# Order of the opening loads, and the chunks of the last layer's experts

## The diff under test

All four token chunks are loaded before the key rows, query rows and the late weights. The issuer now takes the opening loads in the order of `LOADS`, whatever their priority; the estimated landing times and the issue time that the scheduler uses for them are new. The last layer's output tiles are projected and put through the experts in chunks of two, one and one tiles, where it was two and two. All orders come out of `plan()` anew.

```diff
-DONE = {0: [(0, 2), (2, 2), (4, 2), (6, 2)], 1: [(0, 2), (2, 2), (4, 2), (6, 2)], 2: [(0, 2), (2, 2)]}
+DONE = {0: [(0, 2), (2, 2), (4, 2), (6, 2)], 1: [(0, 2), (2, 2), (4, 2), (6, 2)], 2: [(0, 2), (2, 1), (3, 1)]}
...
-LOADS = ["x0", "vectors", "w_early"] + [f"x{c}" for c in range(1, len(PREP[0]))] + ["heads", "keys00", "keys01", "rows00",
-         "rows01", "w_late", "keys10", "keys11", "rows10", "rows11"]
+LOADS = ["x0", "w_early", "vectors", "heads"] + [f"x{c}" for c in range(1, len(PREP[0]))] + [
+    "keys00", "rows00", "keys01", "rows01", "w_late", "keys10", "rows10", "keys11", "rows11"]
...
-LANDING = {("load", "x0"): 3.5, ("load", "x1"): 4.0, ("load", "x2"): 4.5, ("load", "x3"): 5.0, ("load", "w_early"): 4.0, ("load", "heads"): 4.0,
-           ("load", "keys00"): 7.0, ("load", "keys01"): 7.0, ("load", "rows00"): 7.0, ("load", "rows01"): 7.0,
-           ("load", "w_late"): 15.0, ("load", "keys10"): 12.0, ("load", "keys11"): 12.0, ("load", "rows10"): 12.0,
-           ("load", "rows11"): 12.0, ("p_store",): 2.4, ("stack",): 2.5}
+LANDING = {("load", "x0"): 2.0, ("load", "w_early"): 3.5, ("load", "vectors"): 3.0, ("load", "heads"): 3.0,
+           ("load", "x1"): 3.0, ("load", "x2"): 3.5, ("load", "x3"): 4.0, ("load", "keys00"): 5.0, ("load", "rows00"): 6.0,
+           ("load", "keys01"): 7.0, ("load", "rows01"): 8.0, ("load", "w_late"): 18.0, ("load", "keys10"): 20.0,
+           ("load", "rows10"): 21.0, ("load", "keys11"): 22.0, ("load", "rows11"): 23.0, ("p_store",): 2.4, ("stack",): 2.5}
...
-    for name in LOADS:
-        step(("load", name), ("d", ISSUE_US, []))
+    for i, name in enumerate(LOADS):
+        step(("load", name), ("d", 0.5, []))
...
+            if e == "d" and any(o[1][0] == "load" for o in can):
+                can = [("d", ("load", next(n for n in LOADS if ("d", ("load", n)) in can)))]
             op = max(can, key=lambda o: way[o] - RELUCTANCE * other[o] - SWITCH_RELUCTANCE * turns[o])
```

## The computation

```python
x = x + 0.5 * ffn(layernorm(x));  x = x + attn(layernorm(x));  x = x + 0.5 * ffn(layernorm(x))

def attn(x):                    # 16 heads of 8, keys and values repeated from 4 heads
    a = softmax(q @ k.T * 8**-0.5 + slopes * (key_pos - query_pos))
    return (a @ v) @ Wo
def ffn(x):
    h = rms(x, n1_w); q, k = rms(heads(h @ wq.T), qn_w), rms(heads(h @ wk.T), kn_w); v = heads(h @ wv.T)
    ao = (softmax(causal(q @ k.T * 8**-0.5)) @ v) @ wo.T; ao[..., :32] = 0
    x = x + ao; xf = rms(x, n2_w); wts = top-2 softmax weights of xf @ gate_w.T, over 4 experts
    o0 = gelu(xf @ e0_up.T) @ e0_down.T
    o1 = (silu(xf @ e1_w1.T) * (xf @ e1_w2.T)) @ e1_down.T
    o2 = gelu(gelu(gelu(xf @ e2_l1.T) @ e2_l2.T) @ e2_l3.T) @ e2_l4.T
    o3 = gelu(gelu(xf @ e3_down.T) @ e3_up.T) @ e3_out.T
    moe = sum of wts[e] * o_e; moe[..., :32] = 0
    return x + moe
```

## Baseline

| what | value |
| --- | --- |
| time, median of 3 (lowest, highest) | 636.27 us (633.98, 640.53) |
| the profiled execution: its time / span of the slowest core | 633.7 us / 632.0 us |
| spans of the eight cores | 626.4 to 632.0 us |
| PE busy | 575.3 us (91%) |
| DVE / ACT / POOL busy | 456.1 (72%) / 405.1 (64%) / 145.4 us (23%) |
| chain that ended last, by engine | PE 71%, DVE 13%, DMA 7%, ACT 4% |

### Its profile

How to read it: one execution, slowest core, us unless ns; L and a number is a source line. 1 busy time by engine, 2 the same in 40 slices (tenths; PEclk the granted TensorE clock), 3 DMA queues, 4 the chain that set the end, 5 groups by cost and what they waited for, 6 DMA issues and landing times.

```text
span 632.0 us, 12666 instructions; the slowest of 8 cores (626.4 to 632.0 us)
## 1 busy us (share of the span) xinstructions
PE 575.3 (91%) x4816; PEld 279.2 (44%) x4816; DVE 456.1 (72%) x1131; ACT 405.1 (64%) x740; POOL 145.4 (23%) x403
## 2 busy tenths in 40 slices
PE   4279999999999999899988999999999999999865
PEld 3266444444544545434322222343444445656554
DVE  2337799976968658959759998989884667587243
ACT  2224657779578683375764777678888868667621
POOL 5425432211231320400301001120231234311110
PEclk9999999999999999789998899999999989999969
DMA  8842310000030030110110000000220111100000
GB/s 146 216 136 75 93 53 3 4 2 2 2 93 10 6 98 2 51 50 2 52 51 2 2 2 2 3 2 27 70 77 2 43 37 40 41 2 2 12 0 8
DMA packets 26061, 23.99 MB, mean 38 GB/s; under 512 B 5712, under 2 KB 23408, under 8 KB 25712
## 3 DMA queue, kind: packets, MB, share of 16 engines
q1 hardware_dynamic: 26000, 23.18, 14.1%
HBM read 13.84 MB, written 8.91 MB: 36 GB/s over the span
## 4 chain that ended last, share of the span: by engine, by line
PE 71%; DVE 13%; DMA 7%; ACT 4%; SPq 2%; POOL 1%; issue 1%; POOLq 0%; DVEq 0%
PE PS L896 18%; PE PS L875 18%; DVE NM L1144 10%; PE PS L999 10%; PE PS L852 10%; PE PS L832 4%; DMA QS<-scratch_parts 3%; PE PS L855 3%; DMA X<-x 3%; PE PS L1008 2%; PE PS L919 2%; ACT EXPS L1027 2%; PE PS L865 1%; SPq L1531 1%; PE PS L939 1%
## 5 line engine op out<-in xcount | busy, mean ns | idle before, releaser
L1027 ACT ACTIVATE EXPS<-PS 128x512 f32<-128x512 f32 x496 | 280.9, 600 | 112.1 <-PE PS L875 106.8
L1144 DVE TENSOR_REDUCE NM<-PS 128x1 f32<-128x512 f32 (+1 forms) x544 | 315.5, 635 | 46.7 <-PE PS L855 25.6
L875 PE MATMUL PS<-QS,KS 64*128 64x256 bf16 (+2 forms) x992 | 191.4, 279 | 6.7 <-DVE NM L1144 4.3
L852 PE MATMUL PS<-KS,QS 64*128 64x512 bf16 (+1 forms) x544 | 156.5, 382 | 7.1 <-DMA QS<-scratch_parts 5.2
L896 PE MATMUL PS<-EXPS,V 128*32 128x256 f32 (+2 forms) x1984 | 158.9, 397 | 1.0 <-ACT EXPS L1027 1.0
L875 PEld LDWEIGHTS PS<-QS,KS 64*128 64x128 bf16 x992 | 61.4, 95 | 148.5 <-issue 60.3
L999 PE MATMUL PS<-HID,W 128*128 128x256 f32 x228 | 72.7, 438 | 5.2 <-ACT HID L1112 4.0
L896 PEld LDWEIGHTS PS<-EXPS,V 128*32 128x32 f32 x1984 | 40.5, 109 | 48.6 <-issue 35.1
L852 PEld LDWEIGHTS PS<-KS,QS 64*128 64x128 bf16 x544 | 43.6, 97 | 39.9 <-DVE NM L1144 13.1
L1417 POOL TENSOR_SCALAR_AFFINE_SELECT EXPS<-EXPS 128x512 f32<-128x512 f32 x48 | 30.4, 636 | 131.2 <-ACT EXPS L1027 126.1
L999 PEld LDWEIGHTS PS<-HID,W 128*128 128x128 f32 x228 | 41.3, 205 | 23.4 <-issue 8.6
(11 more groups left out here) (116 smaller groups left out, 469.1 us busy)
## 6 DMA issues: line engine op xcount, KB each, us to landing
KS<-scratch_parts SPq DMA_DIRECT2D x24, 192.0 KB
scratch_parts<-PARTS SPq DMA_DIRECT2D x20, 192.0 KB, 2.3
QS<-scratch_parts SPq DMA_DIRECT2D x16, 192.0 KB
scratch_parts<-PARTS SPq DMA_DIRECT2D x20, 128.0 KB, 2.1
W<-weights SPq DMA_DIRECT2D x1, 2050.0 KB, 16.5
scratch_parts<-PARTS SPq DMA_DIRECT2D x24, 64.0 KB, 1.7
KS<-key_rows SPq DMA_DIRECT2D x4, 256.0 KB, 13.3
QS<-query_rows SPq DMA_DIRECT2D x4, 256.0 KB, 15.4
```

Source lines behind the costliest of these rows:

```text
L852: last = pe.matmul(to[:, 0:hi - lo], head_of_stack(QS, g, l, j, a, 1), head_of_stack(KS, g, l, j, lo // P, (hi - lo) // P), start=True, st ...
L875: last = pe.matmul(to[:, k * n * P:(k + 1) * n * P], head_of_stack(KS, g, l, j + k, kt, 1), head_of_stack(QS, g, l, j + k, lo, n), start=T ...
L1027: act.activation(exps(l, u, g, kt)[:, j:j + many, :], ring_bank(s, many * n).rearrange("p (j n) -> p j n", j=many), ACT.Exp).then_inc(sm[" ...
L1144: dve.tensor_reduce(NM[:, i % 2, (lo - k0 * P) // BANK, a - a0, j:j + 1], ring_bank(s, hi - lo), AXX, ALU.max, negate=True).then_inc(sm["v ...
```

## Expected

The prediction took two serial chains, at head and tail, to bound the kernel, with TensorE nearly always busy between. From 636.3 us it took 6 (head) and 3.5 (split, net), for 626.5 us, range 619 to 634.

## On the chip

Run time went up by 3.7%.

The changed kernel took 657.62 us (median of 4; 653.72 to 661.41) against 635.12 us before: a ratio of 1.037, 95% interval 1.025 to 1.050. It is slower, and the forecast was faster. The times are medians of all runs, while the ratios leave out the runs lengthened by a slower state of a die: of the kernel with the late loads held back two runs are left (659.63 and 667.62 us), of the one with Tanh one (643.17 us), so that one is read from its trace, core by core at equal clock.

The account below looks back on a forecast made before the run.

Parts of the forecast that it names:

- the price of the third tile's experts inside the attention: Last layer's attention, TensorE full: the moved tile's work costs about 7 us at full clock, table loads and buffers somewhat more.
- VectorE's wait for the last tokens: Head: sums end at 14.18 us, VectorE waits until 23.24; with tokens early the root runs up to 9.6 us sooner.
- the share that arrives: Head: of up to 9.6 us at the root, 6 us, between 4 and 9, reach the first score matmul.
- this queue: Head: other loads keep transfers busy until about 25 us; first stores of split parts, issued near 18, queue behind them.
- TensorE has no free time there: Attention stretch ahead of the tail: TensorE is busy 30.00 of 30.00 us, so work moved there costs time.
- the tail's chain: From last evacuation to end: one tile instead of two about halves matmuls, gelus and copies, 11 us in all.
- The way named as the strongest to end slower: Stores queue, head gives nothing; split costs 7 us and some 8 extra, returns 7 of 11 at the tail: 644 us.

## Review

### Why the forecast of a faster kernel was wrong

The forecast was 626.5 us (its terms, 636.3 - 6 - 3.5, make 626.8), and the kernel took 657.6. The main cause is the split of the last layer's experts, not the loads. With the split alone the kernel took 654.7 us (1.030 times before); with the loads alone 638.3 (1.005). The step that failed most is the price of the third tile's experts inside the attention: put at about 7 us and somewhat more, it was 23.

**The head.** The prediction said that VectorE's wait for the last tokens delays the first chunk's root, and that removing it brings the first score matmul 6 us forward. The wait went and the root ran 7.2 us earlier (23.93 to 16.77), but the first score matmul came 2.2 us later (40.53 to 42.77). The step that failed is the share that arrives: the first stores of split parts, issued at 20 instead of 27 us, landed only about 33, behind the 2050 KB of late weights and the rows of the second buffer. With those loads issued after the first read back, stores to read back took 5.2 us instead of 13.4 and the first score matmul came 9.4 us earlier, though the queue then struck the second chunk and the kernel as a whole took 668.7 us (1.045 times before). The prediction named this queue and priced it at a third of the gain; it took all of it. The Trainium skill, page "DMA: Bandwidth & Descriptors", section "Queues, rings and completion order", says that each DMA engine consumes the descriptors of an issuer's ring in order. By that rule a store starts behind the loads that were issued ahead of it, and the trace agrees: stores issued from 20.06 us on, behind loads issued by 8.8, let the read back start at 33.45.

**The added work in the attention.** The prediction put about 7 us, and somewhat more for tables and buffers, on laying the third tile's experts into the attention. From the 401st exponential to the last evacuation the kernel took 105.4 us before and 128.6 with the split: 23 us. The clock's part is a measured price times a measured time; the others are estimates at equal clock, and the last is what remains:

- about 8 us: the clock. Low time in this stretch rose from 3.4 to 23.9 us on most cores. Two cores of one kernel that differ in it by 13.7 us differ by 5.4, 0.39 us each, so 20.5 us more cost about 8; other pairs of cores give 0.31 to 0.45, so 6 to 9. This term was missing from the sum.
- about 8 us: the expert matmuls, the term that the prediction had at 7. With them emptied the stretch was no shorter (128.4 us) but held 44.4 us at half clock instead of 25.6; at 0.4 us each the 19 us more hide some 8 us of removed work.
- about 3 us: switching between the tables of exp and gelu. With the gelus as Tanh the usual core took 123.8 us with 20.5 low, where the split's 128 with 23.9 low comes to 126.5 to 127.
- about 4 us that remain: the third tile's projection and turns, and TensorE's waits. Not tested alone.

Of the whole, the clock is the largest piece not foreseen. The prediction argued that TensorE has no free time there (right: 30.00 of 30.00 us busy) and priced the added work at full clock. But new work also reorders the old: VectorE was then full (4.97 of 5 us) and TensorE stood still for 1.35 us, waiting for its maxima (busy 3.50 of 5), and the granted clock fell from 1.00 to 0.50 on all eight cores at 570 to 579 us, where it had stayed at 1.00. With the third tile held back until all attention was done the attention was as before (105.2 us), and neither this pause nor the fall came. Every core of the four kernels that run the third tile's work in the attention has both, pause and fall within 3 us. That the pause brings the fall is still argued from their place: no run took it away alone, and before, six of eight cores passed pauses of 0.5 to 1.3 us at 541 to 546 us without a fall. The Trainium skill, page "TensorE: Matmul & The Clock Gate", section "HAM oscillation — how this bites in real kernels", counts the penalty as half of the throttled time. Here it was less, 0.31 to 0.45 us for each; that a part of the stretch does not wait for TensorE would explain it, and no run shows it.

**The tail.** The prediction halved the tail's chain from two tiles to one: 11 us back. It gave 4.8 (33.3 to 28.5 us). The expert up matmuls on the chain went from 5.85 + 3.56 + 1.98 = 11.4 to 2.78 + 3.34 + 2.06 = 8.2 us, and the down matmuls from 3.80 to 3.72 for half the number: their instructions took 426 instead of 276 ns, since the clock in the last 15 us was 0.50 where it had been 0.96. And the router came onto the path. Before, its exponential needed no table load (606.46 us) and its small VectorE steps ended at 612.41, beside the table load for the first gelu. Now the third tile's last gelu stands ahead of it, so that it waits for a table load of 1.28 us, and TensorE waits for load and steps, 640.56 to 644.37, 3.8 us. Half of a chain's size is not half of its time.

**The net.** 3.2 us at the start, plus 23.0, less 4.8, make 21.4 us; the medians of the timed runs differ by 22.5. The way named as the strongest to end slower, 644 us, had the right parts (stores in the queue, extra cost in the full stretch, a smaller return at the tail) and lacked the clock: it put 15 us on the stretch where 23 came, and 7 on the tail's return where 4.8 came.

### What to carry to other kernels

Work moved from a lonely tail into a stretch where an engine is full cost more than its duration there: some 8 us of matmuls became 23 with the clock, the table switches and the reordering. It returned less than its size at the tail (4.8 us for a forecast of 11), where fixed steps and a half clock remained. Price both sides by rows at the clock that each will have. A load taken out of the way of one wait stays in the same queue: ask which transfer is then behind it, and count the bytes ahead of the first store as well as those ahead of the first load.

### What the runs showed of the hardware

- With less matmul work TensorE was granted its full clock for less of the time: emptying one tile's expert matmuls raised the low time in the stretch from 25.6 to 44.4 us, and the stretch kept its length (128.6 and 128.4 us). The removed work was worth nothing there.
- The fall near 570 us came at the same point of the program, the 465th to 468th exponential, on all eight cores of four kernels: the whole change, the split alone, and two with parts of the tile's work taken out. How long it lasted differed between cores that run the same program, from 6.8 to 58.0 us; it was mostly 20.5 with the matmuls in place and 44.4 or more without. A core that stayed low for 47.8 us took some 7 us longer in that stretch (135.9 against 128.4 in the changed kernel).
- A switch of ScalarE's tables showed as 1.28 us with the next activation right behind it (608.05 to 609.35).
